# The 496 pair products and 16 dense values packed into four row blocks instead of eight

**Profiler page.** How to read it: one execution, slowest core, us unless ns; L and a number is a source line. 1 busy time by engine, 2 the same in 40 slices (tenths; PEclk the granted TensorE clock), 3 DMA queues, 4 the chain that set the end, 5 groups by cost and what they waited for, 6 DMA issues and landing times.

```text
span 622.6 us, 21716 instructions
## 1 busy us (share of the span) xinstructions
PE 569.4 (91%) x9408; PEld 548.7 (88%) x9408; DVE 314.8 (51%) x835; ACT 279.0 (45%) x865; POOL 447.7 (72%) x455
## 2 busy tenths in 40 slices
PE   1566999999999999999999999999999999999886
PEld 1556998999989899898989989899998989899886
DVE  3765645446554544555454455545445554543641
ACT  2533545444434544444454454445445444444552
POOL 6877777777777777777777777777777777777500
PEclk9988999999999999999999999999999999999999
DMA  6684333334343333434333343433334343333300
GB/s 181 215 303 133 112 103 100 106 101 116 100 115 103 107 113 100 115 101 116 106 110 108 99 117 99 118 104 112 105 103 114 102 114 102 106 110 97 92 2 1
DMA packets 26989, 69.43 MB, mean 112 GB/s; under 512 B 8448, under 2 KB 11408, under 8 KB 26768
## 3 DMA queue, kind: packets, MB, share of 16 engines
q0 software_dynamic: 21504, 58.75, 32.9%
q1 hardware_dynamic: 5248, 9.29, 4.8%
q10 hardware_dynamic: 144, 0.01, 0.0%
HBM read 68.01 MB, written 0.01 MB: 109 GB/s over the span
## 4 chain that ended last, share of the span: by engine, by line
PE 89%; DVE 5%; issue 3%; DMA 1%; ACT 1%; POOL 0%; DVEq 0%; ACTq 0%
PE pick_ps L309 27%; PE gram_ps L293 21%; PE mlp_ps L324 19%; PE tr_ps L274 16%; PE mlp_ps L332 5%; PE mlp_ps L339 2%; DVE rest L396 2%; DVE hot L384 1%; DVE parts L398 1%; DMA emb<-tables,rows 1%; DVE dots L210 1%; DVE xt L194 1%; ACT parts L460 1%; ACT xt L454 0%; DMA ids<-idx 0%
## 5 line engine op out<-in xcount | busy, mean ns | idle before, releaser
L260 POOL DMA_INDIRECT emb<-tables,rows x448 | 446.9, 997 | 139.2 <-issue 134.9
L309 PE MATMUL pick_ps<-hot,parts 128*128 128x128 bf16 x3072 | 186.0, 222 | 16.0 <-ACT xt L454 11.2
L309 PEld LDWEIGHTS pick_ps<-hot,parts 128*128 128x128 bf16 x3072 | 178.1, 99 | 20.6 <-issue 14.1
L194 DVE COPY xt<-tr_ps 128x256 f32<-128x256 f32 x224 | 84.5, 419 | 201.4 <-PE tr_ps L274 200.8
L210 ACT COPY dots<-gram_ps 32x64 f32<-32x64 f32 (+1 forms) x512 | 134.8, 263 | 87.5 <-PE gram_ps L293 53.9
L210 DVE COPY dots<-gram_ps 32x64 f32<-32x64 f32 (+1 forms) x512 | 133.4, 261 | 74.1 <-PE gram_ps L293 50.6
L293 PEld LDWEIGHTS gram_ps<-xt 128*64 128x64 f32 x4096 | 125.0, 138 | 27.8 <-issue 27.8
L293 PE MATMUL gram_ps<-xt 128*64 128x64 f32 x4096 | 133.3, 223 | 16.5 <-issue 16.5
L274 PE MATMUL tr_ps<-ident,emb 128*128 128x128 f32 x896 | 129.1, 277 | 14.3 <-DMA emb<-tables,rows 14.3
L324 PE MATMUL mlp_ps<-dots,w_sb 128*128 128x128 f32 x1024 | 126.0, 277 | 3.1 <-DVE dots L210 3.1
L324 PEld LDWEIGHTS mlp_ps<-dots,w_sb 128*128 128x128 f32 x1024 | 119.1, 192 | 4.5 <-DVE dots L210 3.4
(11 more groups left out here) (16 smaller groups left out, 45.4 us busy)
## 6 DMA issues: line engine op xcount, KB each, us to landing
emb<-tables,rows POOLq DMA_INDIRECT x448, 2.8
stage<-picked SPq DMA_DIRECT2D x8, 512.0 KB, 3.8
want<-picked_ids SPq DMA_DIRECT2D x16, 128.0 KB, 3.2
w_sb<-w SPq DMA_DIRECT2D x1, 2048.0 KB, 10.3
w_sb<-w SPq DMA_DIRECT2D x1, 512.0 KB, 11.1
dots<-dense_t SPq DMA_DIRECT2D x16, 8.0 KB
out<-y SPq DMA_DIRECT2D x16, 0.5 KB
ids<-idx SPq DMA_DIRECT2D x1, 210.0 KB, 4.0
```

What stands on the lines that cost most here:

```text
L194: last = copy(xt[:, :, b0:b0 + ns, f0:f0 + nf], src)
L260: nc.gpsimd.indirect_dma_start(out=emb[:, g % RING, :], out_offset=None, in_=tables, in_offset=bass.IndirectOffsetOnAxis(ap=rows[:, g:g + ...
L309: last = nc.tensor.matmul(pick_ps[:, h, :], parts[:, i, f, v, h * P:(h + 1) * P], hot[:, n % 2, v, :], start=(v == 0 and i == 0), stop=(v ...
```

**Starting point.**

- time, median of 3 (lowest to highest): 626.86 us (625.34 to 627.12)
- profiled execution: its time, its span: 625.03 us, 622.6 us
- TensorE matmuls (PE), busy: 569.4 us, 91%
- VectorE (DVE), busy: 314.8 us, 51%
- ScalarE (ACT), busy: 279.0 us, 45%
- GpSimd (POOL), busy: 447.7 us, 72%
- PE busy from 200 to 400 us: 193.75 us
- GpSimd's idle time ahead of gathers: 139.2 us: 134.9 issue (443 times, at most 0.3), 2.4 for transposes, 1.8 for row numbers
- one copy of 32x64 products: 0.26 us
- SyncE issue of the bias load `b2`, the longest small one: 1.15 us
- end of the span: last transposes, wait for their copy: 0.44 us, 1.89 us
- end of the span: from the end of the first layer's last matmul (616.61): 6.0 us
- first load of row numbers, 14 KB, issue to landing: 2.0 us
- TensorE clock, granted: 0.995 of full speed

**Reference program.**

```python
e = jnp.stack([tbl_0[ids[:, 0]], ..., tbl_31[ids[:, 31]]], axis=1)   # (2048, 32, 256)
dots = jnp.einsum('bnd,bmd->bnm', x, x)                              # x = e
z = dots[:, iu, ju]                                                  # i < j: 496 of them
h = jnp.concatenate([z, dense_ctx], axis=1)                          # (2048, 512)
h = jnp.maximum(h @ W_top1 + b_top1, 0.0)                            # 512 -> 512
h = jnp.maximum(h @ W_top2 + b_top2, 0.0)                            # 512 -> 256
y = h @ W_top3                                                       # 256 -> 1
```

**Modification.** The half of the 32x32 products whose columns are 16 to 31 is kept whole, in 4 blocks (`NJ` from 8 to 4); products of two of the first 16 features go to a new buffer `low`, and 15 small DMAs a tile move them into the rows of the same 4 blocks that the triangle leaves free. A sixteenth DMA brings the dense values. Each quadrant is copied by five copies instead of four, the bias of the first layer moves into the relu, which becomes four activations, and pick, first and second layer move to other pairs. `steps_due` becomes `groups_due`, which with `SPREAD = [GROUPS]` gives the same steps.

```diff
-NJ = 8
+HALF = NF // 2
+NJ = HALF // 4
...
-PICK_AT = [1, 3, 9, 11]
-LAYER1_AT = [4, 5, 6, 7]
-LAYER2_AT = 10
+PICK_AT = [2, 5, 10, 12]
+LAYER1_AT = [7, 8, 9, 10]
+LAYER2_AT = 11
...
+        low = sb("low", [P, HALF, P])
...
         def dots_of_quadrant(copy, t, s, q):
+            src = gram_of(s % 2)[Q * q:Q * q + Q, :, Q * (q % SPC):Q * (q % SPC) + Q].rearrange("p g j -> p j g")
+            here = slice(SS * s + q, SS * (s + 1), 4)
             for jj in range(P // Q):
-                lo = 1 if jj == 0 else 0
-                c0 = Q * (q % SPC) + NJ * jj
-                src = gram_of(s % 2)[Q * q:Q * q + Q, :, c0 + lo:c0 + NJ]
-                dst = dots[Q * jj:Q * jj + Q, t % 2, lo:NJ, SS * s + q:SS * (s + 1):4]
-                last = copy(dst, src.rearrange("p g j -> p j g"))
-            return last
+                j0 = HALF + NJ * jj
+                copy(dots[Q * jj:Q * jj + Q, t % 2, :, here], src[:, j0:j0 + NJ, :])
+            own = Q * (t % 2)
+            return copy(low[own:own + HALF, :, here], src[0:HALF, 0:HALF, :])
...
             sp.dma_start(w2_sb[:, :, :], w2.rearrange("(k p) n -> p k n", p=P)).then_inc(consts_loaded, 16)
+            sp.dma_start(b1_sb[:, :], b1).then_inc(consts_loaded, 16)
             sp.dma_start(b2_sb[:, :], b2).then_inc(consts_loaded, 16)
             sp.dma_start(w3_sb[:, :], w3).then_inc(consts_loaded, 16)
-            sp.wait_ge(ones_ready, 1)
             for t in range(NT):
-                if 2 <= t + 1 < NT:
-                    sp.wait_ge(hot_made, 1 + max(pick_number[t - 1, f] for f in range(K)))
-                    sp.dma_start(want[:, (t + 1) % 2, :, :],
-                                 picked_ids[t + 1:t + 2, :].broadcast_to([P, K * P])).then_inc(want_loaded[(t + 1) % 2], 16)
-                if t >= 2:
-                    sp.wait_ge(layer1_done, (t - 1) * KH)
-                sp.dma_start(dots[0:DENSE, t % 2, 0, :], dense_t[:, t * P:(t + 1) * P]).then_inc(dense_loaded[t % 2], 16)
+                if t + 2 < NT:
+                    sp.wait_ge(hot_made, 1 + max(pick_number[t, f] for f in range(K)))
+                    sp.dma_start(want[:, t % 2, :, :],
+                                 picked_ids[t + 2:t + 3, :].broadcast_to([P, K * P])).then_inc(want_loaded[t % 2], 16)
                 if t >= 2:
                     sp.wait_ge(y_copied, t - 1)
                     sp.dma_start(out_row[:, (t - 2) * P:(t - 1) * P], y[:, t % 2, :]).then_inc(out_stored[t % 2], 16)
+                sp.wait_ge(dots_low, (t + 1) * STEPS)
+                sp.wait_ge(dots_high, (t + 1) * STEPS)
+                own = Q * (t % 2)
+                for c in range(HALF - 1):
+                    jj, j = divmod(c + 1, NJ)
+                    sp.dma_start(dots[Q * jj + HALF + c + 1:Q * jj + Q, t % 2, j, :],
+                                 low[own + c + 1:own + HALF, c, :]).then_inc(packed[t % 2], 16)
+                sp.dma_start(dots[HALF:Q, t % 2, 0, :], dense_t[:, t * P:(t + 1) * P]).then_inc(packed[t % 2], 16)
...
-                    pe.wait_ge(dense_loaded[t % 2], 16 * (t // 2 + 1))
+                    pe.wait_ge(packed[t % 2], 16 * HALF * (t // 2 + 1))
...
-            nc.vector.memset(dots[0:Q, :, 0, :], 1.0).then_inc(ones_ready, 1)
...
             def relu1(t):
                 act.wait_ge(layer1_done, (t + 1) * KH)
-                nc.scalar.activation(h1[:, :], mlp_ps[:, :], ACT.Relu).then_inc(h1_ready, 1)
+                if t == 0:
+                    act.wait_ge(consts_loaded, 80)
+                for b in range(KH):
+                    last = nc.scalar.activation(h1[:, b * P:(b + 1) * P], mlp_ps[:, b * P:(b + 1) * P], ACT.Relu,
+                                                bias=b1_sb[:, b:b + 1])
+                last.then_inc(h1_ready, 1)
...
-    w1_l[hi // NJ, lo, hi % NJ] = w1[:iu.size]
-    dense = w1.shape[0] - iu.size
-    w1_l[0, :dense, 0] = w1[iu.size:]
-    w1_l[0, dense, 0] = np.asarray(inputs["b_top1"])
+    column = np.where(hi < HALF, lo + 1, hi - HALF)
+    row = np.where(hi < HALF, hi + HALF, lo)
+    w1_l[column // NJ, row, column % NJ] = w1[:iu.size]
+    w1_l[0, HALF:, 0] = w1[iu.size:]
...
+        "b1": np.ascontiguousarray(np.asarray(inputs["b_top1"]).reshape(-1, P).T),
```

More of the change, by code:

```diff
@@ L35 @@
 SPC = 4 // COLS
+SPREAD = [GROUPS]
 FIRST_PICK_AT = [3, 6, 9, 12]
 SPLIT_AT = [0, 3, 6, 9]
-PICK_AT = [1, 3, 9, 11]
-LAYER1_AT = [4, 5, 6, 7]
-LAYER2_AT = 10
+PICK_AT = [2, 5, 10, 12]
+LAYER1_AT = [7, 8, 9, 10]
+LAYER2_AT = 11
 LAYER3_AT = 12
@@ L54, in dlrm_tower @@
     w2: bass.AP,
+    b1: bass.AP,
     b2: bass.AP,
@@ L68, in dlrm_tower @@
     NQ = NG // PAIR
-    assert DH == 2 and DENSE < Q and KH == 4 and NB2 == 2 and NG % PAIR == 0 and RING % PAIR == 0
+    assert DH == 2 and DENSE == HALF and HALF == 16 and KH == 4 and NB2 == 2 and NG % PAIR == 0 and RING % PAIR == 0
     assert SS == P // FG
@@ L80, in pairs_of, with groups_due @@
         return range(first_pair(t), first_pair(t + 1))
-    def steps_due(q):
+    def groups_due(q):
         due = []
@@ L88, in steps_due, with steps_done @@
                 at = last_pair(t, s) + 2
+                shares = SPREAD
                 if t == 0:
                     at = max(at, FIRST_PICK_AT[-1] + 1 + s // 2)
-                if min(at, NQ) == q:
-                    due.append((t, s))
-        return due
+                    shares = [GROUPS]
+                for k, share in enumerate(shares):
+                    g0 = sum(shares[:k])
+                    if min(at + k, NQ) == q:
+                        due.append((t, s, range(g0, g0 + share)))
+        return due
+    def steps_done(q):
+        return [(t, s) for t, s, groups in groups_due(q) if GROUPS - 1 in groups]
     def picks_due(t, i):
@@ L128, in dlrm_tower @@
         w2_sb = sb("w2_sb", [P, KH, H2])
+        b1_sb = sb("b1_sb", [P, KH])
         b2_sb = sb("b2_sb", [P, NB2])
@@ L149, in dlrm_tower @@
         consts_loaded = sem("consts_loaded")
-        dense_loaded = [sem(f"dense_loaded{i}") for i in range(2)]
+        packed = [sem(f"packed{i}") for i in range(2)]
         ident_zeroed = sem("ident_zeroed")
@@ L153, in dlrm_tower @@
         row_of_ready = sem("row_of_ready")
-        ones_ready = sem("ones_ready")
         rows_ready = sem("rows_ready")
@@ L276, in transpose_pair, with multiply_groups @@
                 last.then_inc(transposed, 1)
[L278 to L287, removed]
+            def multiply_groups(t, s, groups):
+                if groups[0] == 0:
+                    pairs = last_pair(t, s) + 1
+                    pe.wait_ge(copied_even, (pairs + 1) // 2)
+                    pe.wait_ge(copied_odd, pairs // 2)
+                    if s == 0:
+                        pe.wait_ge(pick_copied, 1 + max(pick_number[t, f] for f in range(K)))
+                    if t * STEPS + s >= 2:
+                        pe.wait_ge(dots_low, t * STEPS + s - 1)
+                        pe.wait_ge(dots_high, t * STEPS + s - 1)
+                for g in groups:
                     for h in range(DH):
@@ L294, in multiply_step @@
                                                     start=(h == 0), stop=(h == DH - 1))
-                last.then_inc(multiplied, 1)
+                if groups[-1] == GROUPS - 1:
+                    last.then_inc(multiplied, 1)
             def pick_rows(t, f):
@@ L317, in layer1 @@
                     pe.wait_ge(dots_high, (t + 1) * STEPS)
-                    pe.wait_ge(dense_loaded[t % 2], 16 * (t // 2 + 1))
+                    pe.wait_ge(packed[t % 2], 16 * HALF * (t // 2 + 1))
                     if t == 0:
-                        pe.wait_ge(consts_loaded, 64)
+                        pe.wait_ge(consts_loaded, 80)
                     else:
@@ L346, in _ @@
                     transpose_pair(q)
-                    for step in steps_due(q):
-                        multiply_step(*step)
+                    for t0, s, groups in groups_due(q):
+                        multiply_groups(t0, s, groups)
                     for u, f in picks_due(t, i):
@@ L356, in _ @@
                         layer3(t - 1)
-            for step in steps_due(NQ):
-                multiply_step(*step)
+            for t0, s, groups in groups_due(NQ):
+                multiply_groups(t0, s, groups)
             for b in range(KH):
@@ L418, in _ @@
                 for i, q in enumerate(pairs_of(t)):
-                    for step in steps_due(q - 1):
+                    for step in steps_done(q - 1):
                         copy_dots(*step)
@@ L430, in _ @@
                         copy_y(t - 1)
-            for step in steps_due(NQ - 1) + steps_due(NQ):
+            for step in steps_done(NQ - 1) + steps_done(NQ):
                 copy_dots(*step)
```

**Predicted.** GpSimd's gathers, a second limit beside TensorE, were to bound the kernel: last gather over at 587.6 us plus a tail gives a span of 615, 619 timed, less 3 for shorter gathers: 616 us, range 605 to 625.

**Outcome.** The edit cost 22.8% of the run time.

The change made the kernel slower: 769.28 us (median of 4 runs, 766.08 to 769.99) against 626.18 us before (625.34 to 627.12), a ratio of 1.2275 with a 95% interval of 1.2234 to 1.2316. I had predicted 616 us. The profiled execution of after has a span of 767.9 us, of before 622.6 us.

A forecast was written before the change was run, and what follows sets the result against it.

The forecast's parts named there:

- TensorE sets the pace before, and halving the first layer saves it 63 us.: TensorE, 91% busy before: halving its first layer of 126.0 us saves 63 us, about 3.6 us a tile.
- Price of the packing, sixteen issues of 0.31 us and 2 us of landing: 7 us at the end and nothing on the way.: Kernel's end: sixteen packing DMAs on one queue, 0.31 us an issue plus about 2 us landing, add 7 us.
- About 10 us lie between the last copies and the first layer.: In every tile: about 10 us between the last copies and the first layer, where the packing DMAs run.
- The way to slower that I gave 9%.: Packing DMAs at 1.15 us an issue: TensorE stalls 10 us a tile, 42.5 instead of 36.1, about 710 us; slower 0.09.
- Gathers set the pace once TensorE is faster.: GpSimd's 28 gathers take 36.1 us a tile; from about the ninth tile TensorE waits for them.
- 3 us for gathers that VectorE's compares no longer lengthen: Two long gathers a tile may partly vanish with the new rhythm, up to 15 us; 3 us taken off.
- The tail after the last gather.: From the last gather's end at 587.6 us: landing, transposes, products, copies, packing, layers and relu, to a span of 615.
- 2.8 us of landing: At the kernel's end: the last gather is over at 587.6 us and landed at 590.4.
- 4 us from span to time: Whole kernel: a span of 615 us was taken to mean 619 us timed.

**Why the prediction was wrong.**

I forecast 616 us, 2% faster, and the kernel took 769.28 us, 23% slower. The main cause: the 15 packing DMAs and the load of the dense values are issued one after the other on SyncE's queue, 13.6 us from the last copy of a tile's products to its first layer, while TensorE has only 7.7 us of other work there. TensorE does its work in the order of its program, so it idles 5.9 us a tile (110.8 us in all with the first and the last tile), its granted clock is down to 0.50 behind each of these waits, and the gathers wait for it. With the 15 DMAs left out and all else of the change kept (the products that they bring are then missing), the kernel took 629.25 us, 140 us less.

- **TensorE sets the pace before, and halving the first layer saves it 63 us.** The first claim was right: with shorter gathers the kernel before stayed at 626.99 us. The second was right for the full clock alone. The records of the first layer fell from 126.0 to 72.2 us without the packing DMAs and to 86.4 us with them, since part of them ran at a granted clock of 0.50. All of TensorE's records together came to 575.7 us, more than the 569.4 before.
- **Price of the packing, sixteen issues of 0.31 us and 2 us of landing: 7 us at the end and nothing on the way.** This is the step that failed. I took 0.31 us an issue from the one load of 8 KB a tile, the dense values. That load stood alone after a long wait; behind fifteen others the same load took 0.58 us, with those left out 0.31 again, and the packing DMAs 0.55 to 0.92 us, about 0.75 each. So the chain was 13.6 us long in each tile, where one of 7 us would have been over within TensorE's 7.7 us of other work, and at the end of the kernel, where nothing covers it, the packing cost 10.8 us (25.8 us from the last products to the end, against 15.0 us without the DMAs).
- **About 10 us lie between the last copies and the first layer.** This was too long, and only made the wait longer: 13.6 us would have outlasted 10 as well. I counted four pairs at the pace of the gathers. In the changed kernel TensorE doesn't wait for gathers there and runs the pairs at its own pace, 7.7 us. With the first layer moved three pairs on and the same DMAs, the kernel took 671.18 us, 98 us less.
- **The way to slower that I gave 9%.** I named the mechanism, packing DMAs that outlast the gap and a wait in every tile, and gave 710 us with 1.15 us an issue (6.4 us more in each of fifteen tiles makes 722 us and the longer end comes on top, so 710 was too low by its own terms). The wait came at 0.75 us an issue already and cost more, since I left out the clock: with TensorE's wait filled by useless matmuls, 83 us of records, the kernel took 720.24 us (one run), 49 us less than without them. I should have read the small issues that stand in a row at the start of the kernel before, 0.40 to 0.47 us each, rather than a lone one: sixteen of those make about 7 us of issue, 9 us with the landing, and TensorE's other work filled only 7.7.
- **Gathers set the pace once TensorE is faster.** The changed kernel never got there: GpSimd waited 127.9 us for it. Without the packing it did, and halving the rows of each gather took the time from 629.25 to 613.45 us. But I had taken off 3 us for gathers that VectorE's compares no longer lengthen; instead more of them were lengthened, 56 gathers over 1.1 us instead of 37, and all gathers took 462.4 instead of 446.9 us. The change without its packing is no faster than the kernel before (ratio 1.0029). That the longer gathers took the rest of the gain fits these sums; a run without the lengthening wasn't made.
- **The tail after the last gather.** Without packing, from the end of the last gather to the end of the span 26.6 us passed; my terms without the packing DMAs, but with the load of the dense values that stays, make about 22. They counted the last gather's 0.95 us twice: I added its 2.8 us of landing to its end, while the chain of waits counts a landing from the start of the DMA. And 4 us from span to time were too many: it is 2.4 us in the profiled run before, 2.1 after. Both are small beside what the tail lacked. The last products took 3.65 us and the first layer 6.53 instead of 2.1 and 3.7, at a lower clock behind waits.

A steady tile of the changed kernel, 44.3 instead of 36.1 us, adds up as follows, by records of one tile in its middle: first layer at full clock 3.6 less; wait for the packing 5.9; half clock in the first part of the first layer, the transposes and the products behind it, and the tile's last step of products 1.1 + 0.4 + 0.6 + 1.6; a longer wait for ScalarE's copies, which now stand behind the copy of the last pick, 1.1; the wait for the first relu 0.8. That is 7.9 of 8.2 us; where the other 0.3 us lie I haven't shown.

The Trainium skill puts the fixed cost of one DMA issued from GpSimd at some 2.0 us, most of it completion ("DMA: Bandwidth & Descriptors", section "Anatomy of one DMA — SWDGE (gpsimd) path"), and says of the time on the sequencer that it is usually small beside the DMA itself (section "Issuing engines are not separate DMA queues"). Here, issued from SyncE, the last one landed 2.04 us after its issue began, but the issue of the fifteen ahead of it took 11.2 us: for small copies in a row the measurement is another, and it decides.

**What to carry to other kernels.**

Price a batch of small DMAs by issues that stand in a row, not by a lone one, and compare the whole chain with the work that the waiting engine really has in that stretch at its own pace. For TensorE, add to such a wait the stretch at half clock behind it, here some 2 us behind the 5.9 us of wait and 1.6 us further on. And ask before anything else what the engine beside the bottleneck allows: here even a kernel without the packing, with full gathers, was at best 0.4% faster than before (629.25 us, or 624.21 us with one pick moved, against 626 us): 36.1 us, TensorE's time for a tile, was also what the 28 gathers of a tile took. Fewer and larger packing DMAs, or two engines that issue them, were not tried.

**What the runs showed of the hardware that I had not expected.**

- The issue of a small DMA from SBUF to SBUF depends little on what it moves: 0.55 us for one row, 0.5 KB, 0.92 us for fifteen rows, 7.5 KB in all. The load of the dense values, 8 KB, took 0.31 us to issue when alone and 0.58 us behind fifteen others.
- More work on TensorE made the kernel faster: 44 useless records a tile in its wait kept the granted clock at 1.00 in most tiles, and the time fell from 769.28 to 720.24 us (one run).
- A wait of about 2.1 us was followed by half clock in all fifteen tiles of the changed kernel that have it, but with the filler in the long wait of each tile in only three of fifteen: the length of a wait alone didn't tell whether the clock fell behind it.
- In the tile shown, each gather that began 0.3 to 0.8 us into one of VectorE's compares ended 0.82 or 0.83 us after that compare: 1.26 to 1.73 us, where the others took 0.95 us.
- A gather of 64 rows instead of 128 kept GpSimd nearly as long, 0.90 against 0.95 us (medians over the 448 gathers; the first 24 are full).
